# Two headwise attentions and six layer norms of a four-layer network: the QKV bias put into the product, ScalarE copying the result out, and the norms' reduce, root and spread done per chunk

### What does this kernel compute?

```python
def _layernorm(x, axis=-1, eps=1e-05):
    m = jnp.mean(x, axis=axis, keepdims=True)
    v = jnp.var(x, axis=axis, keepdims=True)
    return (x - m) / jnp.sqrt(v + eps)

def _L0_attn_ref(x, W_qkv, b_qkv, W_out, b_out):     # H = 16 heads of d = 8
    qkv = (jnp.einsum('bsd,de->bse', x, W_qkv) + b_qkv).reshape(B, S, NUM_HEADS, 3 * D_K)
    q, k, v = (qkv[..., :D_K], qkv[..., D_K:2 * D_K], qkv[..., 2 * D_K:])
    scores = jnp.einsum('bshd,bsgd->bshg', q, k) / np.sqrt(D_K)
    attn = jax.nn.softmax(scores, axis=-1)
    context = jnp.einsum('bshg,bsgd->bshd', attn, v).reshape(B, S, NUM_HEADS * D_K)
    return jnp.einsum('bsd,de->bse', context, W_out) + b_out
```

### What does the change do?

In the headwise attentions the bias row is split into three bf16 parts, placed in rows 0, 32 and 64 of a 96-row tile that is otherwise zero, and added in PSUM by one bf16 product with ones ahead of each projection. ScalarE copies the projected block out with Copy in place of VectorE's add. `qkv` has four buffers in place of three, `prod` three in place of two; in a3 the latent is projected one block further ahead. In the layer norms the sums of squares are taken chunk by chunk with the squares as weights, so they land as 128x4 per chunk; Sqrt and reciprocal run per chunk on 128x4, and the spread is a product of the broadcast 128x1 column with the identity. Centring has three PSUM buffers, squares are taken from PSUM, and a Sqrt is run ahead of the first chunk. The set-up at the start loads the tables `average` and `ident` in place of `collect` and `spread_rows`.

```diff
-    centre, collect, spread, eps_col = tables
+    centre, average, eps_col, ident = tables
+    CB = CH // P
...
-        std, rstd = s.sb("std", [NCH, CH]), s.sb("rstd", [NCH, CH])
-        cen_ps, bc_ps = s.ps("cen_ps", [P, 2, CH]), s.ps("bc_ps", [P, 2, CH])
-        var_ps = s.ps("var_ps", [NCH, CH])
+        std, rstd = s.sb("std", [P, NCH, CB]), s.sb("rstd", [P, NCH, CB])
+        cen_ps, var_ps, bc_ps = s.ps("cen_ps", [P, 3, CH]), s.ps("var_ps", [P, 2, CH]), s.ps("bc_ps", [P, 2, CH])
+        warmed = s.sem("warmed")
...
+                def centring(n):
+                    if n >= 3:
+                        pe.wait_ge(kept, n - 2)
+                        pe.wait_ge(squared, n - 2)
+                    nc.tensor.matmul(cen_ps[:, n % 3], centre[:], chunk(src, n), start=True, stop=True).then_inc(centred, 1)
+
                 def variance(n):
                     pe.wait_ge(squared, n + 1)
-                    nc.tensor.matmul(var_ps[:], collect[:, n], sq[:, n % 2], start=n == 0,
-                                     stop=n == NCH - 1).then_inc(collected, 1)
-
-                for n in range(NCH):
                     if n >= 2:
-                        pe.wait_ge(kept, n - 1)
-                    nc.tensor.matmul(cen_ps[:, n % 2], centre[:], chunk(src, n), start=True,
-                                     stop=True).then_inc(centred, 1)
-                    if n:
-                        variance(n - 1)
-                variance(NCH - 1)
-                pe.wait_ge(inverted, 1)
-                for n in range(NCH):
+                        pe.wait_ge(rooted, n - 1)
+                    for j in range(CB):
+                        mm = nc.tensor.matmul(var_ps[:, n % 2, j:j + 1], sq[:, n % 2, j * P:j * P + P], average[:],
+                                              start=True, stop=True)
+                    mm.then_inc(collected, 1)
+
+                def spread(n):
+                    pe.wait_ge(inverted, n + 1)
                     if n >= 2:
                         pe.wait_ge(scaled, n - 1)
-                    nc.tensor.matmul(bc_ps[:, n % 2], spread[:, n], rstd[:], start=True,
-                                     stop=True).then_inc(spread_out, 1)
+                    for j in range(CB):
+                        mm = nc.tensor.matmul(bc_ps[:, n % 2, j * P:j * P + P],
+                                              rstd[:, n, j:j + 1].broadcast_to([P, P]), ident[:], start=True, stop=True)
+                    mm.then_inc(spread_out, 1)
+
+                centring(0)
+                centring(1)
+                for n in range(NCH + 1):
+                    if n + 2 < NCH:
+                        centring(n + 2)
+                    if n < NCH:
+                        variance(n)
+                    if n >= 1:
+                        spread(n - 1)
 
             @block.scalar
             def _(act):
+                nc.scalar.activation(std[:, 0, 0:1], eps_col[:], ACT.Sqrt).then_inc(warmed, 1)
+                act.wait_ge(warmed, 1)
                 for n in range(NCH):
-                    act.wait_ge(kept, n + 1)
+                    act.wait_ge(centred, n + 1)
                     if n >= 2:
                         act.wait_ge(collected, n - 1)
-                    nc.scalar.activation(sq[:, n % 2], chunk(dst, n), ACT.Square).then_inc(squared, 1)
-                act.wait_ge(collected, NCH)
-                nc.scalar.activation(std[:], var_ps[:], ACT.Sqrt, bias=eps_col[0:NCH]).then_inc(rooted, 1)
+                    nc.scalar.activation(sq[:, n % 2], cen_ps[:, n % 3], ACT.Square).then_inc(squared, 1)
+                    act.wait_ge(collected, n + 1)
+                    nc.scalar.activation(std[:, n], var_ps[:, n % 2, 0:CB], ACT.Sqrt, bias=eps_col[:]).then_inc(rooted, 1)
+                    if gain is not None and n >= 2:
+                        act.wait_ge(scaled, n - 1)
+                        nc.scalar.activation(chunk(dst, n - 2), chunk(dst, n - 2), ACT.Identity, bias=shift
+                                             ).then_inc(shifted, 1)
                 if gain is not None:
-                    for n in range(NCH):
+                    for n in range(NCH - 2, NCH):
                         act.wait_ge(scaled, n + 1)
                         nc.scalar.activation(chunk(dst, n), chunk(dst, n), ACT.Identity, bias=shift).then_inc(shifted, 1)
 
             @block.vector
             def _(dve):
-                for n in range(NCH):
-                    dve.wait_ge(centred, n + 1)
-                    nc.vector.tensor_copy(chunk(dst, n), cen_ps[:, n % 2]).then_inc(kept, 1)
-                dve.wait_ge(rooted, 1)
-                nc.vector.reciprocal(rstd[:], std[:]).then_inc(inverted, 1)
-                for n in range(NCH):
+                def keep(n):
+                    dve.wait_ge(squared, n + 1)
+                    nc.vector.tensor_copy(chunk(dst, n), cen_ps[:, n % 3]).then_inc(kept, 1)
+
+                def invert(n):
+                    dve.wait_ge(rooted, n + 1)
+                    nc.vector.reciprocal(rstd[:, n], std[:, n]).then_inc(inverted, 1)
+
+                def scale(n):
                     dve.wait_ge(spread_out, n + 1)
+                    dve.wait_ge(kept, n + 1)
                     if gain is None:
-                        nc.vector.tensor_tensor(chunk(dst, n), chunk(dst, n), bc_ps[:, n % 2],
-                                                ALU.mult).then_inc(scaled, 1)
+                        ins = nc.vector.tensor_tensor(chunk(dst, n), chunk(dst, n), bc_ps[:, n % 2], ALU.mult)
                     else:
-                        nc.vector.scalar_tensor_tensor(out=chunk(dst, n), in0=chunk(dst, n), scalar=gain,
-                                                       in1=bc_ps[:, n % 2], op0=ALU.mult,
-                                                       op1=ALU.mult).then_inc(scaled, 1)
+                        ins = nc.vector.scalar_tensor_tensor(out=chunk(dst, n), in0=chunk(dst, n), scalar=gain,
+                                                             in1=bc_ps[:, n % 2], op0=ALU.mult, op1=ALU.mult)
+                    ins.then_inc(scaled, 1)
+
+                for n in range(NCH + 1):
+                    if n < NCH:
+                        keep(n)
+                    if n < NCH:
+                        invert(n)
+                    if n >= 1:
+                        scale(n - 1)
 
 
...
+        bmid = s.sb("bmid", [1, 3 * D], BF16)
+        bparts, ones = s.sb("bparts", [96, 3 * D], BF16), s.sb("ones", [96, P], BF16)
         wo, bo = s.sb("wo", [P, D]), s.sb("bo", [P, 1])
         ident = s.sb("ident", [P, P])
-        loads = [(wqkv[:], w["wqkv"]), (bqkv[:], w["bqkv"].broadcast_to([P, 3 * D])), (wo[:], w["wo"]),
+        loads = [(wqkv[:], w["wqkv"]), (bqkv[:], w["bqkv"]), (ones[:], c["onesb"][0:96]), (wo[:], w["wo"]),
...
-        qkv = s.sb("qkv", [P, 3, 3 * D])
-        prod = s.sb("prod", [P, 2, HEADS, HEADS, HD])
+        qkv = s.sb("qkv", [P, 4, 3 * D])
+        prod = s.sb("prod", [P, 3, HEADS, HEADS, HD])
...
+                def project(i):
                     if i >= 2:
                         pe.wait_ge(qkv_read, i - 1)
-                    mm = nc.tensor.matmul(qkv_ps[:, i % 2, 0:wqkv.shape[1]], x, wqkv[:], start=True, stop=True)
-                    if not latent:
-                        mm.then_inc(qkv_full, 1)
-
-                def project_up(i):
+                    nc.tensor.matmul(qkv_ps[:, i % 2, 0:3 * D], ones[:], bparts[:], start=True, stop=False,
+                                     skip_group_check=True)
+                    mm = nc.tensor.matmul(qkv_ps[:, i % 2, 0:wqkv.shape[1]], xn[:, i * P:i * P + P], wqkv[:], start=False,
+                                          stop=True, skip_group_check=True)
                     if latent:
                         pe.wait_ge(lat_ready, i + 1)
-                        nc.tensor.matmul(qkv_ps[:, i % 2, D:3 * D], latb[:, i % 2], wup[:], start=True,
-                                         stop=True).then_inc(qkv_full, 1)
+                        mm = nc.tensor.matmul(qkv_ps[:, i % 2, D:3 * D], latb[:, i % 2], wup[:], start=False, stop=True,
+                                              skip_group_check=True)
+                    mm.then_inc(qkv_full, 1)
 
                 def output(i):
...
 
+                pe.wait_ge(bias_step, 5)
+                project_down(0)
                 for i in range(3):
+                    project_down(i + 1)
                     project(i)
-                    project_up(i)
                 for i in range(NB):
+                    if i + 4 < NB:
+                        project_down(i + 4)
                     if i + 3 < NB:
                         project(i + 3)
-                        project_up(i + 3)
                     gather(i)
                     output(i)
...
 
+                def evacuate(i):
+                    act.wait_ge(qkv_full, i + 1)
+                    if i >= 4:
+                        act.wait_ge(pv_ready, i - 3)
```

(98 more changed lines are left out.)

### What did one profiled run look like?

The page is one execution under the profiler, slowest core; times in us unless marked ns, Lnnn a source line. Parts: engine busy times, 40 slices in busy tenths (PEclk is TensorE's granted clock), DMA queues, the critical chain, the costliest instruction groups (busy, mean ns, idle before and its releaser), DMA issues. The chain is left out here.

```text
span 3142.0 us, 49654 instructions
## 1 busy us (share of the span) xinstructions
PE 2364.8 (75%) x18408; PEld 1478.0 (47%) x18408; DVE 1985.7 (63%) x3133; ACT 1267.8 (40%) x2537; POOL 1156.8 (37%) x981
## 2 busy tenths in 40 slices
PE   5776777778677777856878888869588667767886
PEld 2665455543355553312222222458536467725764
DVE  4997777753577773347777677334347554538993
ACT  1001566653366663214655565446113436511111
POOL 2663444430244440013131311172522053429990
PEclk7998999998899997958896888779679869967996
DMA  1001200000000000020211110132300023110000
GB/s 37 1 1 36 67 2 1 1 8 0 31 2 1 1 1 8 6 70 12 62 43 46 50 37 12 48 111 83 101 2 2 8 109 106 58 29 1 1 1 28
DMA packets 92915, 96.19 MB, mean 31 GB/s; under 512 B 14178, under 2 KB 74498, under 8 KB 91658
## 3 DMA queue, kind: packets, MB, share of 16 engines
q1 hardware_dynamic: 62026, 65.15, 7.0%
q0 software_dynamic: 8192, 16.79, 1.6%
q10 hardware_dynamic: 22464, 11.14, 1.2%
HBM read 52.88 MB, written 39.78 MB: 29 GB/s over the span
## 5 line engine op out<-in xcount | busy, mean ns | idle before, releaser
L481 ACT ACTIVATE a_pr<-a_st 128x512 f32<-128x512 f32 (+1 forms) x512 | 266.9, 576 | 231.2 <-PE a_st L373 229.6
L604 DVE TENSOR_REDUCE a_tops<-a_ab 128x8 f32<-128x1024 f32 (+1 forms) x240 | 262.4, 1147 | 128.5 <-PE a_ab L280 125.1
L791 PE MATMUL a_ct_ps<-a_ident,a_pv 128*128 128x128 f32 x2048 | 281.2, 303 | 77.4 <-DVE a_pv L906 77.4
L791 PEld LDWEIGHTS a_ct_ps<-a_ident,a_pv 128*128 128x128 f32 x2048 | 269.4, 216 | 107.0 <-DVE a_pv L906 104.8
L2257 POOL TENSOR_TENSOR f0w_rnorm<-f0w_clipped,f0w_minus_half 128x16 f32<-128x16 f32 x64 | 185.5, 2899 | 333.8 <-DVE f0w_clipped L2281 333.7
L2185 ACT ACTIVATE f0w_ex<-f0w_sv_ps,f0w_shift,f0w_rnorm 128x128 f32<-128x128 f32 x512 | 185.4, 467 | 206.0 <-DVE f0w_shift L2317 206.0
L280 PE MATMUL a_ab<-a_kx,a_qx 48*128 48x128 bf16 (+3 forms) x1152 | 160.1, 313 | 110.6 <-DVE a_tops L604 46.0
L373 PE MATMUL a_st<-a_qx,a_kx 51*128 51x512 bf16 (+3 forms) x768 | 205.8, 372 | 3.1 <-ACT a_pr L481 1.8
L389 PE MATMUL a_ob<-a_pr,a_vq 128*32 128x512 f32 (+3 forms) x1536 | 197.9, 592 | 10.6 <-ACT a_osum L455 10.0
L1267 ACT ACTIVATE f_wc<-f_wall 128x772 f32 x170 | 143.6, 847 | 153.3 <-PE f_y_ps L1213 150.9
L1203 PE MATMUL f_h_ps<-f_xT,f_wc 128*128 128x128 f32 x1360 | 191.9, 288 | 6.3 <-DVE f_xT L1401 6.3
(11 more groups left out here) (321 smaller groups left out, 5330.5 us busy)
## 6 DMA issues: line engine op xcount, KB each, us to landing
a_stacked<-a_part SPq DMA_DIRECT2D x48, 256.0 KB, 3.7
f_xin<-slots_x SPq DMA_DIRECT2D x38, 256.0 KB, 3.2
slots_y<-f_y ACTq DMA_DIRECT2D x38, 256.0 KB, 2.3
f_wall<-in_f_wall SPq DMA_DIRECT2D x2, 3088.0 KB, 11.0
a_kx<-a_stacked SPq DMA_DIRECT2D x32, 192.0 KB, 3.6
a_qx<-a_stacked SPq DMA_DIRECT2D x32, 192.0 KB, 4.7
slots_x<-f0w_zeros SPq DMA_DIRECT2D x1, 3008.0 KB, 16.4
slots_x<-f0w_zeros SPq DMA_DIRECT2D x2, 1216.0 KB, 11.7
```

Source lines behind the costliest of these rows:

```text
L481: nc.scalar.activation(pr[:, i % PRS, e, at:CH], st[:, n % STB, 0:CH - at], ACT.Exp, scale=SCALE8).then_inc(exp_done, 1)
L604: nc.vector.tensor_reduce(out, ab[:, sl, :, 0:cols].rearrange("p j (a n) -> p j a n", n=P), AX.X, ALU.max).then_inc(ab_read["dve"], 1)
L791: mm = nc.tensor.matmul(ct_ps[:, 0:P], pv[:, i % 2, g].rearrange("p h d -> p (h d)"), ident[:], start=g == 0, stop=g == HEADS - 1)
```

### How long did it take before?

| what | value |
| --- | --- |
| time, median of 3 runs | 3154.26 us |
| profiled execution, its own time / its span | 3143.76 / 3142.0 us |
| mean granted TensorE clock | 0.862 of full |
| busy share PE, DVE, ACT, POOL | 75%, 63%, 40%, 37% |
| norm before a0: first product starts, last scaling ends | 14.23, 52.45 us |
| a0, first 32 blocks begin | 53.57 us |
| a3, store of three blocks apart (starts 2930.13 and 2952.36 us) | 22.23 us |

### Did it help?

Faster: a run takes 3.3% less time than it did.

The changed kernel takes 3048.98 us (median of 4 runs, 3044.31 to 3057.71) against 3153.93 us before (4 runs). The ratio is 0.9671, with a 95% interval of 0.9645 to 0.9698: 104 us less by the ratio. The profiled executions' spans are 3042.5 and 3142.0 us, 99.5 us apart.

| stage | before | after | difference |
| --- | --- | --- | --- |
| norm before a0 | 38.2 | 25.3 | -12.9 |
| a0 | 246.6 | 234.4 | -12.2 |
| first norm in f0 (gain and shift) | 38.0 | 28.9 | -9.1 |
| second norm in f0 (gain and shift) | 39.3 | 28.7 | -10.6 |
| norm before the second attention | 37.2 | 24.4 | -12.8 |

The account below looks back on a forecast made before the run. VectorE was taken to bound a0, VectorE, GpSimd and TensorE to be close in a3, and TensorE to bound the new norms' chunks. Attentions about -23 us and norms about -51 sum to -74: 3080 us, range 3050 to 3116.

Parts of the forecast that it names:

- VectorE limits the headwise attention: In a0, VectorE hardly waits; moving the 548 ns evacuation to mostly idle ScalarE takes 17.5 us out of VectorE's chain.
- 15 us less in the first attention, less 2 for setting up the bias parts: In a0, 17.5 us leave VectorE's chain, about 15 after overlaps; bias set-up before the first projection gives 2 back.
- 12 us less in the fourth attention, less 2 for the set-up: In a3, 12 of 17.6 us counted, less 2 for set-up; store every 7.4 us before, VectorE falling to about 6.9.
- nearly 7 by TensorE's load: In a3, TensorE's block, with slower-clocked gathers and the added bias product, was put near 7 us.
- GpSimd's block: In a3, GpSimd's own block of 4.49 us of products and about 2.3 of rotation was given as 6.85 us.
- 8.5 us less in each norm, 51 in all: Six layer norms: each from 38 us to about 29.5, by overlapping centring, variance and spread; about -51 us.
- TensorE bounds a chunk: In the new norms, stages overlap and TensorE sets a chunk's time; eight chunks are 24 to 27 us.
- together 3.0 to 3.4 us: TensorE's time per norm chunk: centring 1.13 us, variance products with weight loads about 0.9, four spreads about 1.0.
- 4 us of start and end: In each new norm, 4 us added to the eight chunks' 24 to 27, giving about 29.5 us.
- The parts of the old norm: Old norm's 38 us: 16 centring and squares, 6 waiting for table load, Sqrt and reciprocal, 14 spreading.
- The way to the other side: In norms, two 1.28 us table loads per chunk and low TensorE clock: norm 45 us, program about 3173; slower, chance 0.03.

### Why the forecast had the right mechanisms and the norms' gain too small

The kernel got 104 us faster by the ratio of the runs (medians 3153.93 and 3048.98 us), where 74 were forecast: 3080 us, with 3050 as the low end, and the measured median stands 1 us under that end. The main cause is the layer norms: run without the new attentions they took 73 us off (58 to 87), and their six stages show 70.4. Of the 12.9 us that the first norm won, 4.3 are the gap in which TensorE stood still, 4.0 the shorter spread and 4.6 the overlap of the chunks. The attentions brought 23.7 us by their stages; run without the new norms, 17 (10 to 24) by the time and 19.9 by their stages. The last 5 us lie in stages that the change does not touch.

- **VectorE limits the headwise attention, and copying the projected block out on ScalarE shortens VectorE's chain: right.** A block went from 7.25 to 6.79 us. With that copy put back on VectorE and all else as changed, it went back to 7.25 us, and the two attentions grew by 14.9 and 16.4 us. In the first attention the further buffers for qkv and the products brought nothing.
- **15 us less in the first attention, less 2 for setting up the bias parts: right in size.** The 31 steps from the first reduce to the last got 14.5 us shorter, and the first reduce came 2.3 us later, counted from the norm's end: 12.2 in all. (The first projection starts 3.8 us behind the norm's end, not 1.1.)
- **12 us less in the fourth attention, less 2 for the set-up: right by two misses that cancel.** The steps there got 15.8 us shorter, as blocks of 7.34 us on the mean became blocks of 6.79, and not of nearly 7 by TensorE's load. The first reduce came 3.8 us later, and the end took 0.5 more: 11.5 in all. GpSimd's block was given as 6.85 us; its two parts of 4.49 and 2.3 add up to 6.79, and it showed 6.75 to 6.79. So after the change GpSimd, the engine that rotates and multiplies, has hardly more room there than VectorE.
- **8.5 us less in each norm, 51 in all: the step that was off.** It was 12.5 to 12.9 us in the four plain norms and 9.1 and 10.6 in the two with gain and shift, 70.4 in all. That TensorE bounds a chunk was right. The term "together 3.0 to 3.4 us" a chunk was too large: it came to 2.65 from one start to the next (centring 0.86, sums of squares 0.81, spread 0.98), since the busy time of a group, 1.13 us for the centring, overlaps the next group's. With 2.65 in it the forecast's own sum, eight chunks and 4 us of start and end, gives 25.2 us; the norm before the first attention took 25.3, not 29.5. That the sum then fits is in part luck, as it is not how the norm runs: four chunks cost 2.65 and one 2.87, the first has no spread beside it, three centrings are done ahead, and the last two steps take 1.9 us as no centring is left.
- **The parts of the old norm.** The forecast put centring and squares at 16 us; they took 18.1, from 14.23 us to the table load at 32.30. The 38 us of a norm, from which it reckoned, were right.
- **Within the norm, the form gave more than the overlap.** With the new products kept but the spreads put behind all chunks, the norm took 30.0 us: of 12.9 us won, 8.3 are the form and 4.6 the overlap. The form takes away the gap of 4.34 us, in which TensorE waited for the end of a table load, a Sqrt and a 3.34 us reciprocal of eight rows (it is 0.18 us for 128 x 4), and 4.0 us of the spread. The old spread ran at a granted clock of 0.50 from start to end. The new one, put behind all chunks, began at 0.50 and was at 1.00 some 5 us after its start; overlapped, it runs at 1.00 in this norm. The Trainium skill, "ScalarE: Activation LUTs", section "What ACT_TABLE_LOAD costs", gives 1283 ns for a load, and this trace has 1.28 us.
- **The way to the other side, a table load twice per chunk and TensorE at half clock.** The table loads did not come: each new norm has a single load, 1.28 us beside its first centring, and the chunks' squares and roots alternate with none. The half clock came in part. It was 1.00 throughout in the norm before the first attention, and at 1.00 after the first 4 us or so in the three other plain norms, but in the two norms with gain and shift it fell to 0.50 for some 6 us near the end. The same norms in a run where it did not fall took 26.7 and 26.5 us in place of 28.9 and 28.7, so this is about 2.2 us of what they gained less than the others. Why it falls there and not in the others, no run shows.
- **TensorE's idle gap as the reason for the slow spread** was a theory read from the traces, and in its strong form it fell. The old kernel with TensorE busy without a break from the last sum to the last spread (five products in the gap, a third buffer for the spread) held 1.00 for some ten spread products and then fell to 0.50 all the same; it got 25 us faster (16 to 33). The old kernel with its gap left as it was, but the spread's 8 rows padded to 128 with zeros, started the spread at 0.50 and was back at 1.00 about 6 us later; it got 27 us faster (18 to 36). So both the gap and the 8-row product take part in the low clock.

What stays open: how far the attentions' last 4 us need the new norms, why the clock falls at the end of two of the norms, and the 5 us in stages that the change does not touch.

### What carries over to other kernels?

Where a per-row statistic of a few numbers is rooted or inverted, put the numbers across the 128 partitions: the same 4096 reciprocals went from 3.34 us in one instruction on 8 partitions to 8 times 0.18. Price a software pipeline from one start to the next on the engine that bounds it, not from the groups' busy times: here that was 2.65 us a chunk in place of 3.0 to 3.4. Where a forecast of two stages comes out right, compare its terms and not only its sum, as two misses can cancel. Before work is moved between two engines that feed each other, look where in the other one's order its result is made. With the copy of the projected block moved to VectorE one block too far ahead, the kernel took about 460 us more than the changed one; at the right distance the two attentions took 31 us more.

### What did the runs show of the hardware?

The granted clock of TensorE does not follow its busy time alone. In the old norm's spread (8 rows on the stationary side, 128x512 f32 out) it stood at 0.50 for all 14.0 us. With the gap ahead of it filled and a third buffer it fell from 1.00 to 0.50 in the middle of the spread, with TensorE busy 2.00 of every 2.00 us. The same products with 120 rows of zeros added, and the gap left, brought it from 0.50 to 1.00 about 6 us into the spread of the norm before the first attention, and the spread took 9.9 to 10.4 us in place of 14.0 in all six norms. Products over 128 rows do not always hold it either: at the end of the changed kernel's first norm with gain and shift it went from 1.00 to 0.50. The Trainium skill, "TensorE: Matmul & The Clock Gate", section "Part 1: The HAM clock gate", names the same two levels, 1.2 and 2.4 GHz, and the 0.50 and 1.00 of this trace agree. The busy share in this profile does not tell which of them holds: TensorE was busy 2.00 of 2.00 us at both.
